# Shifting three block sums by three tiles, and keeping eight tiles instead of six for TensorE, in a mixture-of-experts tail

**Profile.** How to read it: one execution, slowest core, us unless ns; L and a number is a source line. 1 busy time by engine, 2 the same in 40 slices (tenths; PEclk the granted TensorE clock), 3 DMA queues, 4 the chain that set the end, 5 groups by cost and what they waited for, 6 DMA issues and landing times.

```text
span 724.9 us, 11587 instructions
## 1 busy us (share of the span) xinstructions
PE 606.6 (84%) x2693; PEld 442.0 (61%) x2693; DVE 411.5 (57%) x1587; ACT 364.6 (50%) x988; POOL 368.0 (51%) x414
## 2 busy tenths in 40 slices
PE   4999899999987988932098575569999999999997
PEld 3666467557654755610076344348887878888775
DVE  7876658955987696310254121124444444468798
ACT  3767788768674642300102222235655656667661
POOL 4233126406426688777302666655555555566650
PEclk9999999999998998755578677779999999999999
DMA  8996000000002245334303655556655556699967
GB/s 294 400 392 230 0 2 0 1 1 1 1 0 82 101 169 231 123 141 163 126 9 107 210 193 179 176 166 216 182 176 173 183 172 182 184 360 391 362 255 269
DMA packets 62063, 119.69 MB, mean 165 GB/s; under 512 B 8667, under 2 KB 45583, under 8 KB 59951
## 3 DMA queue, kind: packets, MB, share of 16 engines
q1 hardware_dynamic: 47935, 76.84, 31.9%
q0 software_dynamic: 13488, 41.04, 15.2%
q10 hardware_dynamic: 576, 1.08, 0.4%
HBM read 61.29 MB, written 57.64 MB: 164 GB/s over the span
## 4 chain that ended last, share of the span: by engine, by line
PE 60%; DVE 12%; issue 10%; ACT 6%; another core or an unknown queue 5%; POOL 4%; DMA 2%; SPq 0%; ACTq 0%; DVEq 0%; POOLq 0%
PE ps L2041 19%; PE ps L2061 10%; PE ps L1679 6%; PE ps L1892 5%; PE ps L1664 3%; PE ps L1703 3%; POOL xrows L606 3%; PE ps L2054 3%; PE ps L1690 2%; DVE tokrow L746 2%; PE ps L1799 2%; PE ps L1650 2%; ACT hat L1403 2%; ACT hat L1395 1%
## 5 line engine op out<-in xcount | busy, mean ns | idle before, releaser
L2041 PE MATMUL ps<-arena,mats 128*128 x636 | 174.3, 399 | 15.7 <-issue 8.9
L606 POOL DMA_INDIRECT xrows<-tokrow,place_of x128 | 129.2, 1009 | 44.4 <-issue 37.5
L1271 DVE TENSOR_TENSOR mats<-ps,mats 128x128 f32<-128x128 f32 x159 | 46.3, 291 | 162.9 <-ACT mats L1461 107.8
L2041 PEld LDWEIGHTS ps<-arena,mats 128*128 128x128 f32 x636 | 114.1, 200 | 29.0 <-issue 18.9
L2061 PE MATMUL ps<-arena,mats 128*128 x318 | 101.3, 402 | 4.3 <-issue 2.6
L1461 ACT ACTIVATE mats<-ps 128x128 f32<-128x128 f32 x159 | 44.3, 278 | 87.2 <-PE ps L2041 37.0
L701 POOL DMA_INDIRECT yrows<-hatT,mats x48 | 46.0, 958 | 75.7 <-ACT hatT L1478 63.4
L1454 ACT COPY mats<-ps 128x256 f32<-128x256 f32 x159 | 58.2, 366 | 24.3 <-PE ps L1892 17.7
L2054 PE MATMUL ps<-ident,mats 128*128 128x128 f32 x159 | 45.5, 286 | 19.4 <-issue 12.4
L2061 PEld LDWEIGHTS ps<-arena,mats 128*128 128x128 f32 x318 | 50.2, 199 | 18.6 <-issue 7.5
L1395 ACT ACTIVATE hat<-tokrow,total 128x256 f32<-128x256 f32 x96 | 47.6, 499 | 19.9 <-DVE tokrow L746 10.2
(11 more groups left out here) (241 smaller groups left out, 1167.9 us busy)
## 6 DMA issues: line engine op xcount, KB each, us to landing
hat<-xrows SPq DMA_DIRECT2D x81, 160.0 KB
rows<-xrows SPq DMA_DIRECT2D x78, 160.0 KB
arena<-in_experts SPq DMA_DIRECT2D x4, 1920.0 KB
xrows<-padrow SPq DMA_DIRECT2D x32, 160.0 KB
hat<-yrows SPq DMA_DIRECT2D x5, 1024.0 KB
tokrow<-yrows SPq DMA_DIRECT2D x5, 1024.0 KB
hatT<-yrows SPq DMA_DIRECT2D x5, 1024.0 KB
xrows<-padrow SPq DMA_DIRECT2D x1, 4960.0 KB
```

The costliest lines, as they stand in the source:

```text
L606: gp.indirect_dma_start(out=xrows[:, :], out_offset=bass.IndirectOffsetOnAxis(ap=place_of[:, g, k:k + 1], axis=0), in_=tokrow[:, g, :], in ...
L2041: mm = te.matmul(bank(6 + u)[:, 0:2 * I], turned_row[u][:, dc * P:(dc + 1) * P], arena[:, dc * D:(E - 1) * WCOL + (dc + 1) * D][:, bass.ds ...
```

**Timings so far.**

- time, median of 3 runs: 726.85 us (725.57 to 728.19)
- profiled execution: time, span: 726.17 us, 724.9 us
- TensorE busy: 606.6 us (84%)
- VectorE busy: 411.5 us (57%)
- ScalarE busy: 364.6 us (50%)
- GpSimd busy: 368.0 us (51%)
- mean granted TensorE clock over the span: 0.902

**Task.**

```python
h = layernorm(x)                                   # 2048 tokens x 256
scores = sigmoid(h @ gate_w.T)                     # 32 experts; 8 are taken, from 4 of 8 groups
combine = weights of the 8 chosen, normed, * 2.5   # token x expert
g = silu(einsum('th,eih->tei', h, w_gate)); u = einsum('th,eih->tei', h, w_up)
routed = einsum('tei,ehi->th', g * u * combine[:, :, None], w_down)
x = x + routed + shared(h)
```

**Modification.**

`KEPT` goes from 6 to 8, with two more places for the matrices in `shared`, and a wait for the scatters that read that buffer. As the first kept tile (151) is no longer the first of its group of three, `find_tokens` is also called at it, and the group index is taken from the tile's number. `SUM_AT` moves the first three blocks' sums from iterations 120, 123, 126 to 123, 126, 129, and the list is now evenly spaced by three up to 156; `ASK_AT` is shifted with it.

```diff
-KEPT = 6
+KEPT = 8
...
-ASK_AT = [128, 129, 133, 136, 139, 142, 145, 148, 152, 155, 158]
-SUM_AT = [120, 123, 126, 129, 132, 135, 138, 141, 145, 148, 151, 154]
+ASK_AT = [130, 131, 135, 139, 142, 145, 148, 151, 154, 157]
+SUM_AT = [123, 126, 129, 132, 135, 138, 141, 144, 147, 150, 153, 156]
...
-        of_token += [part(tokrow[:, :, :], k * TQ * P, TQ, P) for k in range(KEPT - 4)]
+        of_token += [part(tokrow[:, :, :], k * TQ * P, TQ, P) for k in range(2)]
+
+        of_token += [place(shared, (2 * k + 2) * D, TQ, P) for k in range(2)]
+        OF_SHARED = (YLATE - YHELD + 31) // YGROUP
...
             def spread_tokens(k):
 
+                if k == 6:
+                    ve.wait_ge(scattered[OF_SHARED % YGROUPS], 16 * YGROUP * (OF_SHARED // YGROUPS + 1))
                 ve.tensor_tensor(of_token[k], tile_iota[:, 0:P].rearrange("p (o c) -> p o c", o=1).to_broadcast([P, TQ, P]),
-                                 local[:, k % GROUP, :].rearrange("p (t o) -> p t o", o=1).to_broadcast([P, TQ, P]),
+                                 local[:, (TILES - KEPT + k) % GROUP, :].rearrange("p (t o) -> p t o", o=1).to_broadcast([P, TQ, P]),
                                  ALU.is_equal).then_inc(token_known, 1)
...
                 if 0 <= k < KEPT:
-                    if k % GROUP == 0:
+                    if k == 0 or (TILES - KEPT + k) % GROUP == 0:
                         find_tokens((TILES - KEPT + k) // GROUP)
                     spread_tokens(k)
```

**After the run.** Run time went up by 0.84%.

With the change the kernel takes 733.63 us (median of 10 runs, 731.51 to 737.39) against 727.78 us for the kernel before, timed beside it (10 runs, 724.27 to 730.34). The ratio is 1.0084, with a 95% interval of 1.0061 to 1.0108: slower by 6.1 us (4.4 to 7.9), by 727.78 times the ratio less one.

What follows compares the result with a forecast made beforehand. VectorE and TensorE were taken to set the end together, with TensorE becoming last. From 726.85 us, a final addition 5.5 us later, less 0.6 us for the early stall, gave about 731.8 us, range 728.3 to 733.6.

Steps and rivals of the forecast that it cites:

- the two large terms of the sum: At the kernel's end: tile loop ends about 3.1 us later on VectorE, and 16 more TensorE passes add 3.5 us.
- Sixteen more matmul passes cost 3.5 us behind the loop: TensorE's combination behind the last product: two more tiles are 16 passes at 0.22 us, or 3.5 us.
- The prediction's account of how the time might come out at 726.0 us: Whole kernel: VectorE hides moved sums, early stall and slower restart vanish (1.4 us), extra passes fit; chance of faster 0.05.
- The loop ends 3.1 us later: VectorE behind about tile 150: 3.8 us of added matrices, finding and sums, perhaps 0.7 us absorbed by idle time.
- The shorter scatter path gives nothing: Two tiles leave the scatters: next to nothing to give, as VectorE waits only 0.44 us for the first returned block.
- The early stall in the tile loop gives 0.6 us back: Tile loop: a 0.81 us stall may go, as sums are shifted and evenly spaced; 0.6 us counted.
- The level: Starting time of the kernel before, 726.85 us, to which the forecast's terms were added.

**Why the prediction of 731.8 us was 1.8 us too low.**

The prediction was a loss of 5 us, at 731.8 us with a range of 728.3 to 733.6. Measured were 733.63 us, 0.03 us outside the range, and a loss of 6.1 us (4.4 to 7.9). The direction and the two large terms of the sum were right; on which side of the range's edge the time fell is chance, as the loss is known only to about 2 us.

VectorE makes one product for each of the 159 tiles, and the distances between their starts are what is compared here. The kept tiles are the last ones, which aren't scattered to DRAM: VectorE finds their tokens and makes one matrix set for each, and the combination is TensorE's multiplication of the kept tiles by these sets behind the loop. The sums are VectorE's additions of the rows that come back from DRAM, block by block.

**The main cause of the slowdown is that both additions of work lie on one serial path: VectorE's last stretch of the tile loop, 3.32 us longer, and behind it TensorE's combination, 2.47 us.** From the 150th product to the last addition the changed kernel takes 34.42 us, the kernel before 28.63, and edits made one at a time share out the 5.79 us:

- *Sixteen more matmul passes cost 3.5 us behind the loop (predicted).* They do: 64 passes at 0.216 us instead of 48, and the last starts 6.9 us later (726.7 against 719.8), of which about 3.5 come from the later start and 3.5 from the passes. 1.0 us of it hides in the slack that TensorE had before, which leaves 2.47. VectorE, which set the end before, waits 3.10 us for TensorE after the change. With the passes of two tiles left out and all else kept, 3.06 us came back in the profile. The prediction's account of how the time might come out at 726.0 us let these passes fit into the one microsecond left, which its own rows (16 passes of 0.22 us) ruled out.
- *The loop ends 3.1 us later (predicted).* The distance from product 150 to 159 grew by 3.32 us. With eight kept tiles alone it grew by 1.26 us, with the moved sums alone by 2.06. The whole was forecast 0.2 us too low. Thought of each alone, before they were measured, were 1.4 and 1.5: the sums cost half a microsecond more, as nothing of them was absorbed. In the kernel after, VectorE needs 2.05 to 2.74 us for each of the six iterations from product 152 to 158, where an iteration takes 1.63 us at TensorE's pace. In the stretch that the sums left, product 118 to 150, TensorE sets the pace (busy for 92 to 100% of it before and after), and one block fewer there won nothing (53.83 against 53.80 us with the sums moved alone).
- *The shorter scatter path gives nothing (predicted).* It gives nothing to the time: the wait of 0.44 us for the first returned block is gone, as VectorE comes 3.4 us later to it. It is gone as well with the sums moved alone, where nothing is taken from the scatters.
- *The early stall in the tile loop gives 0.6 us back (predicted). This is the step that failed.* One stall of 0.81 us at 673.51 was read as a fault of the old spacing that the new one would mend. After the change gate and up of a tile took 1.12, 2.28 and 1.93 us at three places instead of 0.86, and from product 118 to 150 the loop took 54.61 us instead of 53.80: 0.8 us lost in the profile where 0.6 were to come back. That isn't shown to be a loss from the new spacing either: four profiles with the new lists gave 53.28, 53.83, 54.61 and 54.94 us, two with the old ones 53.80 and 54.28. Three of the four, all but 53.83, run the same program up to there. The scatter between executions is larger than the 0.6 us, and the term should have been zero, with a wider range.
- *The level.* The prediction started from 726.85 us, three runs. The ten runs beside the changed kernel gave 727.78 us, which is 0.93 of the 1.83 us missed. The rest, 0.9 us, is about the 0.6 us that was not given back, the 0.2 us by which the loop's end was forecast too short, and rounding.

The Trainium skill, page "VectorE: DVE Perf Modes", section "The TRN2 errata — SBUF-src ops pay a fixed extra latency per instruction", gives (N+151)/0.96 ns for an fp32 `tensor_tensor` addition of N elements per partition. Taken for a matrix set, which is a comparison of 512 elements by the same instruction, that is an estimate of 691 ns. The trace agrees, with 681 to 694 ns in the two profiles. On the path the two sets and the finding of tokens together came to 1.26 us with old sums and 1.37 us where they were left out of the changed kernel, less than the 1.9 us of their durations. Most of the difference is time in which VectorE otherwise waits: in the two profiles with the moved sums and without this work it stood idle for 0.39 and 0.49 us in front of product 153.

What stays open: the times of the four variants have intervals of about 2 us either way, so they show that each half of the change costs something (the moved sums alone barely: 0.1 to 4.3 us), and the shares rest on one profile each. That the stretch from product 154 to 159 took 9.07 us in both profiles with the old sums and 10.32 to 10.33 us in all four with the new ones speaks for these shares. A combination started inside the loop, where the two extra tiles might be free, wasn't tried.

**What to carry to other kernels.**

Before work is moved from one engine's tail to another's, write down when each engine finishes the end today: here they were one microsecond apart, and whatever is added behind a common point beyond that is paid in full. Work on an engine in the last iterations also delays all that waits for the loop's last product, so a microsecond counts there that doesn't count earlier: one block of sums fewer between products 118 and 150 gave nothing, and 2.1 us of sums more behind product 150 cost 2.06 us. A single stall in one profile is no gain to be counted on; measure the same stretch in several executions first.

**What the runs showed of the hardware.**

Between 640 and 690 us the DMA engines were fully busy (mean share 0.98 to 1.04 in the six profiles, 341 to 406 GB/s). Just behind it the arrival of a 1 MB read scattered by more than a microsecond: with the same lists, the block of iteration 150 was in place in two executions and kept VectorE waiting for 0.22 and 1.19 us in two others. The 32 iterations from product 118 to 150 took from 53.28 to 54.94 us at a granted clock of 1.00; that the busy DMA engines are the reason isn't shown. Also, a matmul of fp32 with 256 columns shows as two passes (32 matmuls in the kernel's text, 64 in the trace), of 379 ns each, that start 0.216 us apart. What one more pass cost in the combination was the distance of the starts, not the duration in the trace: 64 of them took 13.83 us.
